# A selective scan and mixture-of-experts kernel: the first scans of a phase moved into the seam ahead of it

### What does this kernel compute?

```python
h = _layernorm(x) * (1 + ca) + sa
u, gate = split(h @ in_proj.T);  u = silu(causal_conv(u) + conv_b)
dt_r, Bm, Cm = split(u @ x_proj.T, [128, 16, 16])
dt = softplus(dt_r @ dt_proj.T + dt_proj_b);  A = -exp(A_log)
def step(state, xs):
    dt_t, B_t, C_t, u_t = xs
    dA = exp(dt_t[:, :, None] * A[None])
    state = dA * state + (dt_t * u_t)[:, :, None] * B_t[:, None, :]
    return state, einsum('bdn,bn->bd', state, C_t)
y = (scan(step) + u * D) * silu(gate)
x = x + ga * (y @ out_proj.T)
h = _layernorm(x) * (1 + cb) + sb
x = x + gb * moe(h)      # router top 8, softmax; silu(gate) * up, weighted, down; shared expert
```

### Which lines change?

In phases 1 to 3 the units (0,0), (0,1) and (1,0) of the first body (quarter, and which of its two scans) and the products of quarters 0 and 1 are issued in the seam ahead: the products and the first two units before the residual, the third after the next late pair. Their decays go one after another to the bank in which the copy of B lies otherwise (bank 3, for phase 1 bank 5). That bank also takes the router's logits, so the router's matmuls wait for the third scan, and the copy of B for body 1 waits until the routing weights are made. B and C of the first body are loaded ahead of the late pairs' weights. The decays of units (1,1) and (2,0) are issued after the modulation. In the first phase (`AHEAD_FIRST`) the copy of B and the first decay of nine quarters stand ahead of the conv pieces on ScalarE instead of behind them, and a small Exp of `c_th`, which loads a table, comes before `start_y`, in every phase.

```diff
+    AHEAD_FIRST = range(9, 18)
...
-        def da_banks(p, i):
-
-            return 2 if p == 0 or isinstance(i, int) and i == 0 else 1
-
-        def da_bank(p, i, e):
-            if da_banks(p, i) == 1 or e == 0:
-                return bank[6]
-            return bank[7] if p == 0 else bank[1]
+        def in_seam(p, i, c, e):
+
+            return p > 0 and i == 0 and (c, e) in ((0, 0), (0, 1), (1, 0))
+
+        def da_bank(p, i, c, e):
+            if in_seam(p, i, c, e):
+                return bank[5] if p == 1 else bank[3]
+            if p == 0:
+                return bank[6 + e]
+            return bank[1] if i == 0 and e == 0 else bank[6]
+
+        def da_banks(p, i, c, e):
+
+            return 2 if p == 0 or i == 0 and not in_seam(p, i, c, e) else 1
...
# SyncE
-                if scan:
-                    sp.wait_ge(bc_written, 16 * (p + 1))
-                    load_b(p, 0, 0)
+                if p == 0:
+                    sp.wait_ge(bc_written, 16)
+                    load_b(0, 0, 0)
...
                 at_quarters(sp, p, quarter, piece)
+                if p + 1 < CH:
+                    sp.wait_ge(bc_written, 16 * (p + 2))
+                    for hf in range(HALVES):
+                        load_b(p + 1, 0, hf)
+                        load_c(p + 1, 0, hf)
...
# ScalarE
+                if p > 0 and i == 1 and hf == 0:
+                    sca.wait_ge(wtok_ready, p)
                 nc.scalar.activation(b_bank(p)[:], b_rep[:, hf, :], ACT.Copy).then_inc(b_ps_ready, 1)
...
-                    return moe and (k == 0 or p + 1 < CH and k in AHEAD)
+                    return p + 1 < CH and k in (AHEAD if moe else AHEAD_FIRST)
 
                 def quarter(i, c):
-                    both_done = moe and isinstance(i, int) and i == 0 and c < 2
-                    if scan and not (both_done or isinstance(i, int) and runs_ahead(i * SLOTS + c - 1)):
+                    if scan and moe and i == 0:
+                        if c == 0:
+                            decay(p, 0, 2, 1)
+                        elif c == 1:
+                            decay(p, 0, 3, 0)
+                            decay(p, 0, 3, 1)
+                        elif c == 3:
+                            first_decay(1, 0)
+                        return
+                    if scan and not (runs_ahead(i * SLOTS + c - 1) or moe and i == 1 and c == 0):
                         first_decay(i, c)
...
                 if p + 1 < CH:
                     softplus(p + 1)
+                    nc.scalar.activation(c_th[:], c_th[:], ACT.Exp)
                 for j in late[1:3]:
                     pair_tanh(m, j, j % 2)
                 if p + 1 < CH:
+                    sca.wait_ge(dt_ready, (p + 2) * DB)
+                    sca.wait_ge(dbu_done[1], (p + 1) * QUARTERS // HALVES + FREE)
+                    decay(p + 1, 0, 0, 0)
                     start_y(p + 1)
-                    if not moe:
-                        nc.scalar.activation(c_th[:], c_th[:], ACT.Exp)
+                    decay(p + 1, 0, 0, 1)
+                    decay(p + 1, 0, 1, 0)
...
                     sca.wait_ge(moe_ready, p * KH + 1)
-                    decay(p + 1, 0, 0, 0)
+                    decay(p + 1, 0, 1, 1)
                     if moe:
                         sca.wait_ge(inter_ready, p * PAIRS + 1)
-                    decay(p + 1, 0, 0, 1)
+                    decay(p + 1, 0, 2, 0)
...
# VectorE
+                    elif i == 0:
+                        if c == 0:
+                            unit(p, 0, 1, 1)
+                            inputs(p, 0, 2)
+                        elif c < SLOTS - 1:
+                            unit(p, 0, c + 1, 0)
+                            unit(p, 0, c + 1, 1)
+                            if c == 1:
+                                inputs(p, 0, 3)
+                        else:
+                            inputs(p, 1, 0)
...
                 for j in late[2:3]:
                     late_pair(m, j)
+                if p + 1 < CH:
+                    for c in range(2):
+                        inputs(p + 1, 0, c)
+                        unit(p + 1, 0, 0, c)
                 if scan:
                     residual(p)
-                for j in late[3:]:
+                for j in late[3:4]:
+                    late_pair(m, j)
+                if p + 1 < CH:
+                    unit(p + 1, 0, 1, 0)
+                for j in late[4:]:
                     late_pair(m, j)
...
# TensorE
             def router_logits(p):
                 pe.wait_ge(moe_ready, (p + 1) * KH)
+                if p + 1 < CH:
+                    pe.wait_ge(scan_done, (p + 1) * BODIES * 2 * SLOTS + 3 + 2 * FREE)
```

More of the change, by code:

```diff
@@ L393, in _ @@
                     load_x(p + 1)
-                if scan:
-                    sp.wait_ge(bc_written, 16 * (p + 1))
-                    load_b(p, 0, 0)
+                if p == 0:
+                    sp.wait_ge(bc_written, 16)
+                    load_b(0, 0, 0)
                 def quarter(i, c):
-                    if scan and c == 0:
+                    loaded = p > 0 and i == 0
+                    if scan and c == 0 and not loaded:
                         load_b(p, i, 1)
@@ L406, in quarter @@
                             load_routing(m, j, j)
-                    if scan and c % 2 == 0:
+                    if scan and c % 2 == 0 and not loaded:
                         load_c(p, i, c // 2)
@@ L610, in decay @@
                 d = 2 * (c % 2) + e
-                sca.wait_ge(scan_done, unit - da_banks(p, i) + 1 + 2 * FREE)
-                nc.scalar.activation(da_bank(p, i, e)[:], dt[p % 2][:, d, :], ACT.Exp,
+                sca.wait_ge(scan_done, unit - da_banks(p, i, c, e) + 1 + 2 * FREE)
+                nc.scalar.activation(da_bank(p, i, c, e)[:], dt[p % 2][:, d, :], ACT.Exp,
                                      scale=a_neg[:, d, bass.ds(i * HALVES + c // 2, 1)]).then_inc(da_ready, 1)
@@ L703, in runs_ahead @@
                 def runs_ahead(k):
-                    return moe and (k == 0 or p + 1 < CH and k in AHEAD)
+                    return p + 1 < CH and k in (AHEAD if moe else AHEAD_FIRST)
                 def quarter(i, c):
-                    both_done = moe and isinstance(i, int) and i == 0 and c < 2
-                    if scan and not (both_done or isinstance(i, int) and runs_ahead(i * SLOTS + c - 1)):
+                    if scan and moe and i == 0:
[8 more added lines that the diff above has]
+                    if scan and not (runs_ahead(i * SLOTS + c - 1) or moe and i == 1 and c == 0):
                         first_decay(i, c)
-                    if moe and not (isinstance(i, int) and i == 0):
+                    if moe and i > 0:
                         pair_tanh(m, (i - 1) * SLOTS + c, c % 2)
-                    if scan and not both_done:
+                    if scan:
                         decay(p, i, c, 1)
@@ L718, in piece @@
                         first_decay((k + 1) // SLOTS, (k + 1) % SLOTS)
-                        if k == 0:
-                            decay(p, 0, 1, 1)
                     if moe:
@@ L748, in _ @@
                 if p + 1 < CH:
-                    sca.wait_ge(dt_ready, (p + 2) * DB)
                     sca.wait_ge(moe_ready, p * KH + 1)
-                    decay(p + 1, 0, 0, 0)
+                    decay(p + 1, 0, 1, 1)
                     if moe:
                         sca.wait_ge(inter_ready, p * PAIRS + 1)
-                    decay(p + 1, 0, 0, 1)
+                    decay(p + 1, 0, 2, 0)
                 if moe:
@@ L947, in unit @@
                 d_input = d_bu_shared if p == 0 and c == SLOTS - 1 and i < SHARED else d_bu[:, r]
-                v.tensor_tensor_scan(states[:, hf, d, :], da_bank(p, i, e)[:], d_input[:, e, :],
+                v.tensor_tensor_scan(states[:, hf, d, :], da_bank(p, i, c, e)[:], d_input[:, e, :],
                                      carry[:, d, bass.ds(i * HALVES + hf, 1)], ALU.mult, ALU.add) \
@@ L1109, in quarter @@
                             pair_weigh(m, j, c, i)
-                    else:
-                        if isinstance(i, int) and i == 0 and c == 0:
-                            inputs(p, i, c)
+                    elif i == 0:
[9 more added lines that the diff above has]
+                            inputs(p, 1, 0)
+                    else:
                         unit(p, i, c, 0)
```

### Where does the old version spend its time?

How to read it: one execution, slowest core, us unless ns; L and a number is a source line. 1 busy time by engine, 2 the same in 40 slices (tenths; PEclk the granted TensorE clock), 3 DMA queues, 4 the chain that set the end, 5 groups by cost and what they waited for, 6 DMA issues and landing times.

```text
span 1059.6 us, 9577 instructions
## 1 busy us (share of the span) xinstructions
PE 959.4 (91%) x2416; PEld 431.9 (41%) x2416; DVE 839.5 (79%) x1191; ACT 384.0 (36%) x616; POOL 614.1 (58%) x542
## 2 busy tenths in 40 slices
PE   7868886859999999959989999889999999999997
PEld 3323322514334445424334445434444464444443
DVE  5698798799999795999999796999999864444443
ACT  3535554334444343434444343444444211111111
POOL 2358567378778883478778792699999800000000
PEclk8989999979999999979999999989999999999998
DMA  4211120434444452434444453345555423444431
GB/s 165 71 55 55 52 82 30 129 105 132 145 136 142 140 152 86 152 100 150 135 135 151 135 164 116 96 152 174 177 176 172 135 84 115 125 130 131 132 127 50
DMA packets 84507, 129.57 MB, mean 122 GB/s; under 512 B 11740, under 2 KB 32860, under 8 KB 84324
## 3 DMA queue, kind: packets, MB, share of 16 engines
q1 hardware_dynamic: 84144, 128.41, 39.0%
q10 hardware_dynamic: 308, 0.54, 0.2%
HBM read 126.01 MB, written 2.90 MB: 122 GB/s over the span
## 4 chain that ended last, share of the span: by engine, by line
PE 66%; DVE 22%; issue 6%; ACT 3%; DMA 1%; POOL 1%; DVEq 0%; SPq 0%; ACTq 0%; POOLq 0%
PE bank L1303 18%; PE bank L1281 17%; PE bank L1292 17%; DVE states L948 8%; DVE d_bu L933 6%; PE bank L1343 3%; PE bank L1252 2%; PE bank L1212 2%; PE bank L1320 1%; POOL prod L476 1%; DVE bank L906 1%; PE bank L1178 1%; DVE bank L965 1%; DVE act L956 1%; ACT bank L620 1%
## 5 line engine op out<-in xcount | busy, mean ns | idle before, releaser
L476 POOL TENSOR_TENSOR prod<-states,c_repl 128x512 f32<-128x512 f32 x256 | 324.5, 1273 | 174.1 <-DVE states L948 170.3
L948 DVE TENSOR_TENSOR_SCAN states<-bank,carry,d_bu 128x512 f32<-128x512 f32 x248 | 312.0, 1271 | 7.1 <-ACT bank L612 4.5
L612 ACT ACTIVATE bank<-dt,a_neg 128x512 f32<-128x512 f32 x256 | 175.4, 690 | 257.0 <-DVE states L948 256.7
L1281 PE MATMUL bank<-h_moe,w_gu 128*128 128x512 f32 x512 | 249.0, 609 | 19.3 <-DVE inter L975 18.8
L485 POOL TENSOR_TENSOR y<-y,prod 128x512 f32<-128x512 f32 x192 | 251.1, 1308 | 21.8 <-issue 0.6
L1292 PE MATMUL bank<-h_moe,w_gu 128*128 128x512 f32 x512 | 246.2, 604 | 17.0 <-DVE bank L965 17.0
L1303 PE MATMUL bank<-inter,w_down 128*128 128x512 f32 (+1 forms) x528 | 249.0, 594 | 1.4 <-DVE inter L975 1.4
L626 ACT ACTIVATE act<-bank 128x512 f32<-128x512 f32 x132 | 78.6, 595 | 275.5 <-PE bank L1281 250.7
L1281 PEld LDWEIGHTS bank<-h_moe,w_gu 128*128 128x128 f32 x512 | 95.8, 194 | 151.4 <-issue 150.9
L1292 PEld LDWEIGHTS bank<-h_moe,w_gu 128*128 128x128 f32 x512 | 98.3, 193 | 143.0 <-issue 121.2
L1303 PEld LDWEIGHTS bank<-inter,w_down 128*128 128x128 f32 (+1 forms) x528 | 100.3, 191 | 125.2 <-issue 124.8
(11 more groups left out here) (144 smaller groups left out, 539.5 us busy)
## 6 DMA issues: line engine op xcount, KB each, us to landing
w_gu<-pair_w SPq DMA_DIRECT2D x132, 256.0 KB, 2.7
w_rep<-w_scratch SPq DMA_DIRECT2D x264, 128.0 KB, 3.2
w_down<-pair_w SPq DMA_DIRECT2D x132, 128.0 KB, 2.6
b_rep<-bc_scratch SPq DMA_DIRECT2D x64, 256.0 KB, 3.9
c_repl<-bc_scratch SPq DMA_DIRECT2D x64, 256.0 KB, 3.9
x_tok<-x_in SPq DMA_DIRECT2D x4, 512.0 KB, 3.7
out_dram<-x_mid SPq DMA_DIRECT2D x4, 512.0 KB, 2.8
w_in<-in_proj SPq DMA_DIRECT2D x1, 1024.0 KB, 5.9
```

The source lines that it names most:

```text
L476: nc.gpsimd.tensor_tensor(prod[:, r, e, :], states[:, hf, d, :], c_repl[:, hf, :], ALU.mult).then_inc(prod_done[hf], 1)
L612: nc.scalar.activation(da_bank(p, i, e)[:], dt[p % 2][:, d, :], ACT.Exp, scale=a_neg[:, d, bass.ds(i * HALVES + c // 2, 1)]).then_inc(da_r ...
L948: v.tensor_tensor_scan(states[:, hf, d, :], da_bank(p, i, e)[:], d_input[:, e, :], carry[:, d, bass.ds(i * HALVES + hf, 1)], ALU.mult, ALU ...
L1281: last = mm(gate_ps[q][:], w_gu[:, s, k * 2 * P:k * 2 * P + P], h_moe[:, k, :], start=(k == 0), stop=(k == KH - 1))
```

### How long did it take before?

| | before |
|---|---|
| time, median of 3 runs | 1062.72 us (1061.3 to 1063.09) |
| the profiled execution's own time | 1061.39 us |
| its span | 1059.6 us |
| TensorE matmul busy | 959.4 us (91%) |
| VectorE busy | 839.5 us (79%) |
| ScalarE busy | 384.0 us (36%) |
| GpSimd busy | 614.1 us (58%) |
| mean granted TensorE clock | 0.97 |
| chain that ended last, by engine | PE 66%, DVE 22%, issue 6%, ACT 3% |

### Faster or slower?

Faster: a run takes 1.6% less time than it did.

The changed kernel takes 1045.32 us (median of 4 runs, 1043.18 to 1046.67) against 1062.01 us for the kernel before beside it: ratio 0.9844, 95% interval 0.9827 to 0.986, so 16.7 us faster. The span of the profiled execution went from 1059.6 to 1043.5 us. Busy times hardly moved (VectorE 839.5 to 842.4 us, TensorE matmul 959.4 to 954.9); VectorE's share of the chain fell from 22% to 18%, and TensorE's rose from 66% to 71%.

A forecast was written before the change was run, and what follows sets the result against it. The prediction took TensorE to bound the seams and VectorE the first bodies behind them. Seams 14.4 us plus first phase 4 us gave -18.4 us, discounted to -16 us: 1047 us, range 1041 to 1057.

The forecast's parts named there:

- the seam had room: Seam, 404 to 430 us: TensorE sets the time and VectorE is busy 15.76 of 25 us, leaving idle time.
- the first body was VectorE's: From 432.9 us to the gate matmul at 471.43: chain almost all VectorE's; 6.3 us leave it, 4.8 us per seam.
- what was taken off per seam: At each seam: 1.5 us off the 6.3 us for order and the router matmuls' new wait.
- small discount: Whole kernel: waits that move to GpSimd or the routing loads cut the sum from -18.4 to -16 us.
- the whole stretch behind a seam move with VectorE's work: Behind three seams: the stretch moves as a whole, both engines nearly full; 3 x 4.8 = 14.4 us.
- the first phase: First phase: copy and decay ahead of the conv piece save some 1 us in each of four loops, 4 us.
- The rival way to slower: Seam scans delay gating's successors and late pairs; TensorE stalls 5 us per seam before the router: 1068 us; slower 0.05.

### Why was the prediction right?

- **The main cause.** The 16.7 us come from two independent moves. Work that VectorE did on the path that set the end, in each phase's first body, went into a seam where TensorE set the time and VectorE was idle; and in the first phase a copy and a decay no longer stood behind ScalarE's wait for TensorE. With the second alone the kernel took 1055.9 us (ratio 0.9936), with the first alone 1049.02 us (ratio 0.988), with both 1045.32 us (ratio 0.9844).
- **Right: the seam had room.** The prediction read from the chain that TensorE sets the seam's time and that VectorE is busy in 15.76 of 25 us there. After the change TensorE is full in 26.00 of 26.00 us, and VectorE in 21.82.
- **Right: the first body was VectorE's.** Three scans and two products, 6.3 us, were to leave it, with 4.8 us left per seam. The phases behind the three seams became 3.75, 2.05 and 4.97 us shorter, in all 10.8 instead of 14.4. The third looks like the size that was predicted, but some 1 us of it may be the spread between executions: two other executions in which that seam was as before took 202.85 and 202.97 us there, against 203.80.
- **The mis-sized term: what was taken off per seam.** The 1.5 us were to pay for a later residual, later pairs and the router matmuls' new wait. These cost less: counted from gating to VectorE's small steps for the next chunk's norm, the stretch behind the first seam became 5.26 us shorter, and the one behind the second 5.65 us in an execution that lacked the clock's fall told below, so 0.6 to 1.0 us of the 6.3 were lost. None of it shows at TensorE: behind the second seam's norm the matmuls follow one another without a gap, the transposes of the normed tokens come 1.97 us after the norm's end (421.52 us against 418.17 + 1.38), and the router's matmuls wait for nothing. Two losses that the sum did not hold came later and were larger, 2.4 and 3.4 us over the phases.
- **The first of them: the small steps.** GpSimd held up VectorE's small steps for the next chunk's norm: four took 1.16 to 1.26 us where 0.16 or 0.17 is their length, against three held before. Their stretch took 6.50 us (451.49 to 457.99) in phase 2, before 5.05 (463.77 to 468.82), so 1.45 us went there; in phase 1 it was 6.43 (219.50 to 225.93) against 5.45 (229.33 to 234.78), so 0.98.
- **Shown, not argued.** With the load of one row of C moved ahead of the routing weights' loads, so that GpSimd's last sum ended with the first of these steps, only that one stayed long, and the kernel took 1038.25 us, 7 us less than the changed kernel (in its trace 6.1 us at these steps, and 1.6 since the clock's fall told below was absent behind the second seam); phase 3, where the load was moved as well but no such steps stand, did not change (198.84 against 198.83 us). The prediction's small discount for "waits that move to GpSimd or to the routing loads" named the place, without saying how the wait would reach VectorE. The Trainium skill, page "SBUF — State Buffer", section "Who interferes with whom", states that a VectorE instruction with two inputs in SBUF contends with a GpSimd instruction that reads SBUF, and that the later one is blocked in full; the trace agrees, with held steps that end within 0.03 us of GpSimd's. Three of the four have two inputs in SBUF; the first, with one such input and a constant, was held as well, and so was the one that stayed long.
- **The second: TensorE took over a part of the path.** The prediction let the whole stretch behind a seam move with VectorE's work. Behind the second and the third seam of the changed kernel TensorE's granted clock fell (0.50, that is 1.2 GHz, from 429 to 432 us), matmuls there took 1.7 us longer, and VectorE, now ahead of them, stood idle for 1.69 and 1.68 us before a gate step (`z_gate`) in the first body. With the seam's part alone the clock was 1.00, that is 2.4 GHz, behind the second seam, VectorE did not wait, and the stretch from gating to the small steps became 5.65 us shorter instead of 3.96. The fall is not the change's: the kernel before has it behind its third seam (0.72 in the mean from 670 to 676 us), where VectorE's longer work set the path and did not wait for TensorE. Why it comes in one execution and not in another is open.
- **Too small: the first phase.** The prediction took 1 us in each of four loops, 4 us, off a loop of 9.4 us with some 8 us of VectorE's work. The loop fell by 1.64 us, from 9.39 to 7.75, and phase 0 became 5.5 us shorter (5.0 with the order of ScalarE alone). In the loop of 9.39 us VectorE was busy for 7.76 and TensorE for 8.02; now VectorE is busy for 7.71 of 7.75 and TensorE for all of it, since the conv matmuls that waited for u get it earlier. So all of VectorE's idle time in that loop went, and not only 1 us of it.
- **Luck in the total.** The seams gave 3.6 us less than their sum and the first phase 1.5 us more, and the discount of 2.4 us, named for GpSimd and the routing loads, covered the rest. That 1047 lies so near 1045.32 owes something to errors of opposite sign.
- **The rival way to slower** was a stall of 5 us per seam at the router. It did not come about: behind the second seam the third scan ends at 422.91 us (421.64 + 1.27), and the router's matmuls start at 424.28, straight behind the down matmuls.
- **The loads were not it.** B and C of the first body loaded earlier, without any scan moved, gave a ratio of 1.0005 (0.9993 to 1.0017).

### What carries over to other kernels?

Work of an engine that sets the time in one stretch is worth most of its length (here 5.3 to 5.7 of 6.3 us) when it fits into idle time of the same engine where another sets the time, until another engine takes over the path. Read both stretches from the chain before sizing it, ask which engine comes next once this one is faster, and then look behind the stretch for the engine that is released relative to it. An engine that comes earlier can meet another's work that is held by something else: here a load stuck behind unrelated loads that the same engine issued first kept GpSimd's work in place while VectorE moved up, and one moved issue was worth 6.1 us at VectorE's small steps. Four small instructions of 0.17 us are not small when each can be held for a whole instruction of another engine.

### What did the runs show of the hardware?

- A VectorE step on 128x4 elements with its inputs in SBUF lasted 1.16 to 1.26 us instead of 0.16 or 0.17 when it started during a GpSimd instruction of 1.26 us on 128x512 elements, until that ended. A step that started in the 0.15 us between two GpSimd instructions kept its 0.17 us (452.98 us). A step with one input in PSUM was not held: the gate step at 443.50 us took 0.68 us beside GpSimd's sum from 442.97 to 444.25.
- The products of dt*u and B, with both inputs in SBUF, took 1.22 and 1.20 us in the second seam, where GpSimd was idle when they started. A GpSimd product that started 0.23 us after the second of them (409.78 against 409.55 us) took 2.09 us instead of 1.27. In the kernel before, the product at 436.67 us of its trace started during a GpSimd product (435.72 to 436.98) and took 1.40 us.
